# A fused attention and expert kernel: the last two batches' shared rows made later, and two scores moved into the softmax

**Trace summary.** How to read it: one execution, slowest core, us unless ns; L and a number is a source line. 1 busy time by engine, 2 the same in 40 slices (tenths; PEclk the granted TensorE clock), 3 DMA queues, 4 the chain that set the end, 5 groups by cost and what they waited for, 6 DMA issues and landing times.

```text
span 511.6 us, 7374 instructions
## 1 busy us (share of the span) xinstructions
PE 438.1 (86%) x2246; PEld 359.2 (70%) x2246; DVE 440.5 (86%) x526; ACT 227.3 (44%) x544; POOL 276.5 (54%) x214
## 2 busy tenths in 40 slices
PE   1499997899898999999999997999999793819991
PEld 1488856785555788888888885888788672405981
DVE  5999569959981599989938996999799999999997
ACT  1146565734232555555646553555555342122131
POOL 2330004742341475888888888888887894344000
PEclk9999998999999999999999998999999997867996
DMA  8856715538245836982999299829983996699943
GB/s 298 300 214 193 211 41 184 167 97 233 82 145 185 226 96 174 262 221 79 260 269 244 90 251 250 234 85 246 267 227 86 273 263 189 223 299 365 359 154 136
DMA packets 44842, 104.59 MB, mean 204 GB/s; under 512 B 6849, under 2 KB 23490, under 8 KB 43782
## 3 DMA queue, kind: packets, MB, share of 16 engines
q1 hardware_dynamic: 38086, 86.56, 56.0%
q0 software_dynamic: 6720, 17.58, 12.4%
HBM read 35.95 MB, written 21.76 MB: 113 GB/s over the span
## 4 chain that ended last, share of the span: by engine, by line
PE 33%; POOL 23%; DVE 18%; issue 15%; DMA 6%; ACT 3%; SPq 1%; POOLq 0%; DVEq 0%
POOL acc L603 9%; PE bank_d L1041 8%; POOL routed L610 8%; PE bank_d L1032 7%; POOL xs L573 7%; PE bank_d L1102 5%; DMA w_e<-shared 3%; PE q_ps L1041 3%; DVE sco L897 2%; DMA xs<-normalised,reads 2%; PE bank_d L1037 1%; PE bank_d L1054 1%; DVE vslots L984 1%; DVE vslots L864 1%; DVE vslots L957 1%
## 5 line engine op out<-in xcount | busy, mean ns | idle before, releaser
L1032 PE MATMUL bank_d<-w_e,tile_f 128*128 x560 | 144.3, 380 | 0.1
L603 POOL TENSOR_TENSOR acc<-acc,vslots 128x1024 f32<-128x1024 f32 x42 | 100.1, 2383 | 54.2 <-DVE vslots L957 53.4
L1032 PEld LDWEIGHTS bank_d<-w_e,tile_f 128*128 128x128 f32 x560 | 96.6, 191 | 8.3 <-issue 0.3
L573 POOL DMA_INDIRECT xs<-normalised,reads x70 | 75.9, 1084 | 39.0 <-ACT tile_f L688 16.7
L610 POOL DMA_INDIRECT routed<-ys,writes x70 | 73.7, 1053 | 20.6 <-issue 19.8
L957 DVE TENSOR_TENSOR vslots<-vslots,prb_ps 128x1024 f32<-128x1024 f32 x42 | 50.6, 1211 | 21.3 <-DMA vslots<-v 21.3
L892 DVE TENSOR_TENSOR kslot<-q_ps,kslot 128x1024 f32<-128x1024 f32 x48 | 58.4, 1218 | 3.5 <-DMA kslot<-rows 3.5
L897 DVE TENSOR_REDUCE sco<-kslot 128x64 f32<-128x1024 f32 x48 | 57.4, 1211 | 0.0
L1030 PE MATMUL bank_d<-brow,tile_row 128*128 128x256 f32 x140 | 53.2, 380 | 1.5 <-ACT tile_f L688 1.0
L706 ACT ACTIVATE ys<-bank_d,slot_w 128x256 f32<-128x256 f32 x70 | 33.2, 474 | 39.7 <-PE bank_d L1032 39.7
L589 POOL TENSOR_TENSOR vslots<-vslots,cst 128x560 f32<-128x560 f32 x8 | 14.8, 1856 | 53.0 <-DVE vslots L864 53.0
(11 more groups left out here) (175 smaller groups left out, 862.1 us busy)
## 6 DMA issues: line engine op xcount, KB each, us to landing
kslot<-rows SPq DMA_DIRECT2D x24, 448.0 KB
vslots<-v SPq DMA_DIRECT2D x21, 448.0 KB
rows<-in_x SPq DMA_DIRECT2D x16, 512.0 KB, 9.0
normalised<-rows SPq DMA_DIRECT2D x8, 512.0 KB, 2.6
w_e<-routed SPq DMA_DIRECT2D x4, 1024.0 KB, 8.8
kslot<-rows SPq DMA_DIRECT2D x8, 504.0 KB
kslot<-rows SPq DMA_DIRECT2D x8, 480.0 KB
w_e<-in_w SPq DMA_DIRECT2D x2, 1792.0 KB, 10.7
```

The source lines that it names most:

```text
L573: pool.indirect_dma_start(xs[:, m % XR, :], None, xn_dram, bass.IndirectOffsetOnAxis(ap=reads[:, m:m + 1], axis=0), bounds_check=NT * P - ...
L603: pool.tensor_tensor(dst, dst, src, ALU.add).then_inc(pv_added[b % 2], 1)
L1032: mm = pe.matmul(o, left(c), right(c), start=False, stop=c == CH - 1)
```

**Starting point.**

- time, median of 3: 513.97 us (513.72 to 514.86)
- the profiled execution: 513.42 us, its span 511.6 us, mean granted clock 0.959
- TensorE busy: 438.1 us (86%)
- VectorE busy: 440.5 us (86%)
- ScalarE busy: 227.3 us (44%)
- GpSimd busy: 276.5 us (54%)
- DMA: 104.59 MB, mean 204 GB/s

**Reference program.**

```python
B, T, C, H = 8, 512, 256, 16           # Dh = 16; float32
xn = layernorm(x)
# attention: each token looks back at distances 0, 1, 2, 4, ..., 256 only
q, k, v = split(xn @ W_qkv + b_qkv)
attn = where(mask, einsum('bhtd,bhsd->bhts', q, k) * Dh ** -0.5, -inf)
s = einsum('bhts,bhsd->bhtd', softmax(attn), v) @ W_proj + b_proj
# feed-forward: one shared expert for each token and 2 of 7 routed ones
sh = gelu(xn @ sw1 + sb1) @ sw2 + sb2
logits = xn @ gate_w.T + expert_bias
w = softmax(top2(logits))
routed = sum over the two experts e of w_e * (gelu(xn @ rw1[e] + rb1[e]) @ rw2[e] + rb2[e])
out = x + s * silu(sh + routed)
```

**Change tried.** The shared rows of batches 6 and 7 leave the stretch of batch 1's scores and are made beside the scores of batch 7. They stay in SBUF, in the places (the two score products' buffers) where they are summed, instead of going to DRAM and back. To free the shared expert's weights for so long, two of the buffers for routed rows change places, and two loads wait for the late stages. One expert tile moves from batch 3 to batch 1. The first two products of the next batch's scores and one reduction go between `sm1` and `sm2`, behind the two value products.

```diff
@@ -152,9 +152,11 @@
     return out
 
 
-TILES_AT = {1: 3, 2: 13, 3: 14, 4: 14, 5: 13, 6: 13}
+TILES_AT = {1: 4, 2: 13, 3: 13, 4: 14, 5: 13, 6: 13}
 INPUTS_AT = {3: 2, 4: 1, 5: 1, 6: 1, 7: 1, 8: 2}
-SHARED_AT = {1: (2, 3, 4, 5, 6, 7)}
+SHARED_AT = {1: (2, 3, 4, 5)}
+
+LATE = (6, 7)
 
 
 def shared(b):
@@ -169,7 +171,8 @@
         main[at:at] = stages
 
     b = B - 1
-    place(("sred", b, HALF), ("gload", 0), ("gload", 1))
+    place(("sred", b, HALF), ("gload", 0), ("gload", 1), *shared(LATE[0]))
+    place(("sred", b, WHOLE + 1), *shared(LATE[1]))
     place(("sred", b, WHOLE + 3), ("gload", 2), ("gsum", 0, 0), ("gsum", 0, 1))
     place(("sred", b, ND - 2), ("gload", 3), ("gsum", 1, 0), ("gsum", 1, 1), ("band",))
     place(("pv", b - 1, ND - 2), ("gload", 4), ("gload", 6), ("gsum", 2, 0), ("gsum", 2, 1))
@@ -193,12 +196,16 @@
     return out + [("proj", B - 1, 1), ("comb", 6), ("store", 6), ("comb", 7), ("store", 7)]
 
 
+def first_scores(b):
+    return [("smul", b, 0), ("smul", b, 1), ("sred", b, 0)]
+
+
 def attention(b):
 
     if b == B:
 
         return last_products()
-    s = [("smul", b, 0)] if b < B else []
+    s = [("smul", b, 0)]
     for i in range(ND):
         if b < B:
             s += [("smul", b, i + 1)] if i + 1 < ND else []
@@ -209,7 +216,10 @@
         if 0 < b and i < ND - 2:
             s += pv(b - 1, i)
     if 0 < b < B:
-        s += [("sm1", b)] + pv(b - 1, ND - 2) + pv(b - 1, ND - 1) + [("sm2", b)]
+
+        s += [("sm1", b)] + pv(b - 1, ND - 2) + pv(b - 1, ND - 1) + (first_scores(b + 1) if b < B - 1 else []) + [("sm2", b)]
+    if b > 1:
+        s = [x for x in s if x not in first_scores(b)]
     return s
 
 
@@ -379,7 +389,7 @@
 
 
 
-            y = [w1_f[:, 0:2 * TC], w1_f[:, 2 * TC:4 * TC], flat(ys[:]), flat(kslot[:, 0:2]), flat(kslot[:, 2:4])]
+            y = [w1_f[:, 0:2 * TC], flat(ys[:]), w1_f[:, 2 * TC:4 * TC], flat(kslot[:, 0:2]), flat(kslot[:, 2:4])]
             g = [w2_f[:, i * TC:(i + 1) * TC] for i in range(4)] + [xs_f[:, TC:2 * TC], flat(acc[1][:]), prod[0][:], prod[1][:]]
             return (y[b % GS if b < 2 * GS else b - GS].rearrange("p (t k c) -> p t k c", t=TT, k=2), g[b],
                     rows_f[:, C + b * TC:C + (b + 1) * TC])
@@ -521,7 +531,7 @@
                         m = n - VS
                         sp.wait_ge(*sums(m // NSH, m % NSH + WHOLE))
                     shift(vslots[:, n % VS, :], vbuf[b % 2][:], DIST[i], v_in[n % VS])
-                if kind == "shdn":
+                if kind == "shdn" and a[0] not in LATE:
                     b, j = a
                     drained(sp, ("shdn", b, j))
                     sp.dma_start(shared_b[b, :, 2 * j:2 * j + 2, :], shb[j].rearrange("p (t c) -> p t c", c=C))\
@@ -537,13 +547,19 @@
                     if GS <= b < 2 * GS:
                         assert b - GS < OWN
                         drained(sp, ("gsum", b - GS, 0), ("gsum", b - GS, 1))
+                    if b == 2:
+
+                        drained(sp, ("shup", LATE[1], 0), ("shup", LATE[1], 1))
+                    if b == 3:
+                        drained(sp, ("shdn", LATE[1], 0), ("shdn", LATE[1], 1))
                     if b == 5:
                         drained(sp, ("mix", b, 0), ("mix", b, 1))
                     if b >= 2 * GS:
                         sp.wait_ge(sred_done, B * ND)
                     y, g, xo = comb(b)
                     sp.dma_start(y.rearrange("p t k c -> p (t k c)"), routed_b[b]).then_inc(g_in[b], 16)
-                    sp.dma_start(g, flat(shared_b[b])).then_inc(g_in[b], 16)
+                    if b not in LATE:
+                        sp.dma_start(g, flat(shared_b[b])).then_inc(g_in[b], 16)
                 if kind == "store":
                     b = a[0]
                     g = comb(b)[1].rearrange("p (t c) -> p t c", c=C)
@@ -655,6 +671,11 @@
                 if kind == "shdn":
                     b, j = a
                     src, free = full(act, stage)
+                    if b in LATE:
+
+                        act.wait_ge(sred_done, (B - 1) * ND + WHOLE)
+                        act.activation(comb(b)[1][:, j * T:(j + 1) * T], src[:], ACT.Copy).then_inc(free, 1)
+                        continue
                     if b:
                         act.wait_ge(sh_out[j], 16 * b)
                     act.activation(shb[j], src[:], ACT.Copy).then_inc(free, 1)
@@ -694,7 +715,7 @@
                     m = a[0]
                     src, free = full(act, stage)
                     if m < 2:
-                        act.wait_ge(sh_out[0], 16 * B)
+                        act.wait_ge(sh_out[0], 16 * (B - len(LATE)))
                     act.activation(hr_t[:, m % 2], src[:, 0:C], ACT.Copy).then_inc(free, 1)
                 if kind == "dn":
                     m = a[0]
@@ -702,7 +723,7 @@
                     if m >= YR:
                         act.wait_ge(y_out[m % YR], 16 * (m // YR))
                     elif m < 2:
-                        act.wait_ge(sh_out[1], 16 * B)
+                        act.wait_ge(sh_out[1], 16 * (B - len(LATE)))
                     act.activation(ys[:, m % YR], src[:, 0:C], ACT.Copy, scale=slot_w[:, m:m + 1]).then_inc(free, 1)
                 if kind == "gsum":
                     b, j = a
@@ -988,7 +1009,9 @@
                     b = a[0]
                     y, g, xo = comb(b)
                     rows_of = g.rearrange("p (t c) -> p t c", c=C)
-                    dve.wait_ge(g_in[b], 32)
+                    if b in LATE:
+                        drained(dve, ("shdn", b, 0), ("shdn", b, 1))
+                    dve.wait_ge(g_in[b], 16 if b in LATE else 32)
                     dve.tensor_tensor(y[:, :, 0, :], y[:, :, 0, :], y[:, :, 1, :], ALU.add).then_inc(added, 1)
                     dve.wait_ge(added, 2 * (b - OWN) + 1)
                     dve.tensor_tensor(rows_of, y[:, :, 0, :], rows_of, ALU.add).then_inc(added, 1)
```

**After the run.** The kernel now needs 3.1% less time.

The changed kernel takes 498.6 us (median of 4 runs, 498.05 to 499.15), against 514.41 us of the kernel before in runs beside it (513.72 to 516.05). The ratio is 0.9688, with a 95% interval of 0.9661 to 0.9716: 3.1% or 15.8 us faster, and inside the predicted range of 496 to 506. The profiled execution has a span of 496.5 us (511.6 before).

The account below looks back on a forecast made before the run. The prediction took TensorE's queue to hold up VectorE in batch 1's softmax, and VectorE to set the pace beside the last scores. From 514.0 us, minus 14 upstream, minus 1 for first scores, plus 1 loss: 500 us, range 496 to 506.

Parts of the forecast that it names:

- who held the wait: Batch 1's softmax: VectorE's 14.13 us wait for ScalarE's exponent comes from shared-row evictions ahead of it, which wait for TensorE.
- about 14 us upstream: Batch 1's exponent and batch 2's queries come about 14 us earlier, near 156 to 160 us.
- the 3 us: The expert tile put into the stretch ahead of batch 2's queries costs TensorE 3 us or so, by estimate.
- the later stretches, as a sum: Later batches run as before, only shifted: no VectorE, GpSimd or shift work grows there, and one tile leaves.
- first scores ahead of the sum, taken at 1 us: Moving the next batch's first scores ahead of the exponents' sum fills what wait is left, a gain of 1 us.
- the waits for the exponent as 16.1 us in all: VectorE's waits for the exponent sum to 16.1 us, 14.1 in batch 1, so the scores' move has little to fill elsewhere.
- VectorE ready at 158.3 us: Batch 1's softmax: VectorE finishes its last product at 158.3 us, just when exponent and queries come, near 156 to 160.
- 1 us of loss beside the last scores: The moved 16.9 us fit TensorE's 22.4 free us there; a slower clock and later routed-row sums cost 1 us.
- The strongest case against: Beside the last scores, moved work takes 23 us at 0.73 clock and doesn't fit: 517 us; chance of slower 0.04.

**Why the prediction was right.**

**The cause.** The kernel became faster because two batches of shared rows, 16.9 us of TensorE's queue (8.46 us each), left the place ahead of batch 1's last exponent and of batch 2's queries. VectorE, the busiest engine, stood still there for 14.13 us. With these rows moved alone, tile and first scores as before, the kernel took 499.1 us against 516.03 (ratio 0.9673); with one of the two batches moved it took 505.65 us against 515.93 (0.9844, interval 0.9791 to 0.9897), about half.

**Right: who held the wait.** The forecast read the wait for ScalarE's exponent as one for TensorE, because ScalarE evicts the shared rows ahead of the exponent in plan order. Over two batches of shared rows in the kernel before (start:end, length, busy PE, PEld, DVE, ACT, POOL with counts, granted clock, DMA share, GB/s):

```profile
150.57:167.49 16.92, 15.18 (x53) 9.67 (x52) 4.48 (x6) 5.14 (x8) 2.35 (x1) 1.00 0.58 187
```

TensorE was busy 15.18 of 16.92 us and ScalarE 5.14, so ScalarE had time to spare. With the rows moved alone the sum behind the exponent came at 158.82 us instead of 172.44. The Trainium skill says in "PSUM — Partial Sum Buffer", section "Engine vs sequencer instructions", that ScalarE's, VectorE's and GpSimd's queues are strictly first in, first out. The trace agrees: the exponent's input was ready at 152.8 us (151.98 plus 0.82), yet ScalarE stood idle for 2.38 us, waiting for a result of TensorE, ahead of the eviction at 157.27, and began the exponent only at 171.67.

**Right in size, for a cause that the forecast named only in part: about 14 us upstream.** The forecast had exponent and queries about 14 us earlier: 16.9 us less some 3 for the expert tile that moves to batch 1. The queries started 13.56 us earlier (156.61 after 170.17). But with the tile left in batch 3 the sum behind the exponent also came only 13.6 us earlier. The plan spreads shared rows and tiles over the stretch by their cost, so with fewer shared rows more of the tiles' work stands ahead of the queries, whether a tile is added or not: between the last shared rows and the queries the plan of the kernel before has two stages of one tile, that of the changed kernel five of two tiles, and that of the kernel with the rows moved alone six of three. Of the 16.9 us, 2.2 went this way: from the start of batch 5's shared rows to the queries' matmuls 27.90 us passed before (142.11 to 170.01) and 13.15 after (143.30 to 156.45). The other 1.2 us are the later start of batch 5's rows. That the 3 us fitted is partly luck.

**Right: the later stretches, as a sum.** From the first value product behind batch 1's softmax to the sum of the last exponents 283.86 us passed before and 281.78 after. The 2.1 us were not traced to a cause, and they are within what executions differ by. The kernel with the late shared rows left out has the same plan as the changed kernel up to the sum of batch 6's exponents, and to that point it took 241.94 us where the changed kernel took 239.16 and the kernel before 240.20.

**Wrong: first scores ahead of the sum, taken at 1 us.** Put into the kernel before alone they changed nothing: 515.45 against 516.03 us, ratio 0.9999 (0.9982 to 1.0017). They need the queries, which came from the same queue on TensorE, so the idle time of 14.13 us became one of 14.45 us with the queries as its end. Even with the shared rows out of the way, and all else as in the change, taking the scores' move back gave 500.41 us, ratio 0.9699 (0.9683 to 0.9715), against 0.9688 (0.9661 to 0.9716) with it. In the changed kernel the new order even held the sum back: the exponent was there at 158.85 us, but VectorE waited for the queries until 160.33, and its first value product behind the softmax came at 165.82 us, where it came at 164.20 with the rows moved alone. The forecast also took the waits for the exponent as 16.1 us in all, from a part of the trace. Over the whole trace of the kernel before the waits view (total, times, longest) has

```profile
DVE red L914 <- ACT ex L664: 21.0, 3, 14.1
```

The third is 4.83 us at batch 0's softmax, and the change left it as it was (4.82).

**Wrong in a detail: VectorE ready at 158.3 us, so that hardly a wait would be left.** It was ready at 154.66 us (152.32 plus 2.34), because 3.16 us of waiting for a shifted v and 1.48 for a shifted k ahead of it were gone in the same trace. 5.67 us of waiting for the queries were left. The forecast of the time was not hurt, since it rested on when the queries come.

**Mis-sized: 1 us of loss beside the last scores.** No loss showed. With the late shared rows left out altogether the kernel took 501.76 us, not less than with them. TensorE had the room: it was busy 28.32 of 50.7 us before and 44.76 of 51.6 after, while VectorE set the pace at 49.07 and 50.34 us. The part from the sum of the last exponents to the end took 49.9 us before and 48.9 after. Whether that 1.0 us is an effect of the moved rows is not shown: in the other profiled executions this part took 49.2 and 51.0 us with the rows in their old place, 48.9 and 50.0 with them late, 48.9 with one of the two batches late, and 50.1 without them.

**The strongest case against** was moved work that doesn't fit at the lower clock. It reckoned with the clock that the kernel before had late in its last scores, 0.73 over 30 us; with the moved work the granted clock over the last scores was 1.00.

**Ruled out: the traffic by itself.** The change also saves the store and the reload of these rows, 2.1 of 104.6 MB. With that traffic dropped and the work left in its old place the kernel took 515.92 us against 515.93, and the wait was 13.97 us.

The forecast's terms make 14 + 1 - 1 = 14 us. The profiled executions differ by 15.1 us: 12.0 at the first value product behind the softmax, 2.1 from there to the last exponents and 1.0 in the rest. The first part is explained and carries the gain. That the sum came so near is partly luck: neither of the two terms of 1 us came as forecast, and no cause is shown for the last 3.1 us.

**What to carry to other kernels.**

A wait that a profile puts down to a lightly used engine may be a queue: look at what stands ahead of the awaited instruction in that engine's order, and at who feeds that. Price a cut by when the awaited result will come, not by the length of the wait, since the waiting engine also moves: with one of two batches moved the wait fell only from 14.13 to 11.39 us, but it ended 7.7 us earlier, and the lead was still 7.8 us at the sum of the last exponents. Work with a late deadline can go where its engine is idle and another sets the pace. Filling a wait with work that hangs on the same blocked engine brought nothing here.

**What the runs showed of the hardware that was not expected.**

TensorE's added work beside the last scores went with a higher clock. Over the 20 us ahead of the sum of the last exponents the windows view has, for the kernel before:

```profile
441.70:461.70 20.00, 8.36 (x25) 4.25 (x23) 18.73 (x19) 6.00 (x8) 10.77 (x6) 0.77 0.91 272
```

for the changed kernel:

```profile
427.60:447.60 20.00, 16.48 (x57) 9.68 (x55) 19.19 (x19) 9.52 (x15) 10.76 (x6) 1.00 0.91 270
```

and for the changed kernel without the late rows:

```profile
430.30:450.30 20.00, 11.35 (x31) 5.62 (x29) 18.52 (x19) 6.60 (x9) 10.76 (x6) 0.84 0.94 277
```

So 8.36 us of work in 20 went with a mean clock of 0.77, a mixture of the levels 1.2 and 2.4 GHz, and 16.48 us with full speed throughout. In the kernel before TensorE had stood idle for 11.64 us, for a load, ahead of the sums that follow at 461.66 us, and two of their matmuls took 2.04 us there, after 1.02 us ahead of the idle time. The changed kernel was not spared this: its own last load was awaited for 4.04 us, up to 448.12, and the first two matmuls behind it took 2.04 us too. The Trainium skill says in "TensorE: Matmul & The Clock Gate", Part 1, that the clock is gated when the array is idle and that activity releases it; these windows agree.

A higher clock ahead of the last exponents did not fix the time of what follows. The changed kernel with its first scores put back also had 1.00 over those 20 us, and TensorE then waited 4.35 us for a load. Its two windows, and the second one in the changed kernel:

```profile
428.70:448.70 20.00, 16.04 (x52) 9.05 (x50) 18.96 (x20) 8.98 (x13) 10.78 (x6) 1.00 0.91 260
448.70:461.40 12.70, 11.48 (x41) 6.71 (x42) 11.45 (x11) 1.55 (x3) 4.29 (x2) 0.73 0.83 320
...
447.60:460.30 12.70, 12.18 (x60) 8.31 (x61) 12.36 (x12) 1.57 (x3) 4.31 (x2) 0.87 0.94 374
```

After waits of nearly the same length the granted clock was 0.73 in the one and 0.87 in the other. The part up to the end took 50.0 us with the scores put back (498.7 less 448.7), with a wait of 1.0 us for TensorE's turned probabilities, like the kernel before, and 48.9 us in the changed kernel. Whether the clock or the time at which the load lands makes this difference was not separated.
